# GpSimd's low-part subtractions in four instructions of 256 columns each

### What does this kernel compute?

```python
# x: (4, 512, 128); ctx_768: (4, 77, 96); 16 heads of 8; 8 experts of 512, the best 2 per token
x = x + _L0_xattn_ref(_layernorm(x), ctx_768, Wq, bq, Wkv, bkv, Wo, bo)   # softmax cross attention
x = x + _L0_ffn_ref(_layernorm(x), gate_w, wg, wu, wd)
# _L0_ffn_ref, for each token:
logits = x_flat @ gate_w.T
top_v, top_i = jax.lax.top_k(logits, 2)
probs = jax.nn.softmax(top_v)
hidden = jax.nn.silu(x_flat @ wge.T) * (x_flat @ wue.T)       # per expert
out = acc + we[:, None] * (hidden @ wde.T)
```

### Which lines change?

Each subtraction of GpSimd is issued as four instructions of 256 columns, one after another on the same engine; the last of them signals that the low part is complete. VectorE's subtractions stay whole.

```diff
+LOW_PARTS = 4
...
                 elif kind == "LP":
                     pool.wait_ge(s_whi[b], 1)
-                    pool.tensor_tensor(wlo[:, b], wgu_s[:, b % STAGED], whi[:, b].bitcast(F32), ALU.subtract).then_inc(s_wlo[b], 1)
+                    for n in range(LOW_PARTS):
+                        part = slice(2 * I // LOW_PARTS * n, 2 * I // LOW_PARTS * (n + 1))
+                        ins = pool.tensor_tensor(wlo[:, b, part], wgu_s[:, b % STAGED, part], whi[:, b, part].bitcast(F32), ALU.subtract)
+                    ins.then_inc(s_wlo[b], 1)
```

### What does the profiler show before the change?

How to read it: one execution, slowest core, us unless ns; L and a number is a source line. 1 busy time by engine, 2 the same in 40 slices (tenths; PEclk the granted TensorE clock), 3 DMA queues, 4 the chain that set the end, 5 groups by cost and what they waited for, 6 DMA issues and landing times.

```text
span 236.7 us, 5311 instructions
## 1 busy us (share of the span) xinstructions
PE 208.0 (88%) x1313; PEld 158.4 (67%) x1314; DVE 158.2 (67%) x590; ACT 118.0 (50%) x204; POOL 119.3 (50%) x142
## 2 busy tenths in 40 slices
PE   7999999999886998379999998899899999999900
PEld 7676464665543453258888886788788888888900
DVE  5687988788997378956968677444445455444472
ACT  2504775678793576444553443445444455545300
POOL 6397694550887078634576657633333333333330
PEclk9999999999997599959999999999999999999965
DMA  6170543544731961012121224311111111115534
GB/s 171 58 200 31 111 161 77 160 153 139 244 111 39 303 183 34 24 37 50 33 77 56 68 82 112 83 45 45 49 44 45 45 45 43 34 29 142 179 101 167
DMA packets 17316, 22.56 MB, mean 95 GB/s; under 512 B 3162, under 2 KB 10911, under 8 KB 17294
## 3 DMA queue, kind: packets, MB, share of 16 engines
q1 hardware_dynamic: 13752, 17.02, 25.8%
q0 software_dynamic: 2272, 4.24, 5.5%
q10 hardware_dynamic: 1270, 1.04, 1.3%
HBM read 12.60 MB, written 6.73 MB: 82 GB/s over the span
## 4 chain that ended last, share of the span: by engine, by line
PE 61%; DMA 13%; DVE 11%; issue 6%; POOL 4%; ACT 1%; SPq 1%; DVEq 0%; POOLq 0%; ACTq 0%
PE work L633 11%; PE st L611 6%; PE st L612 6%; PE st L613 6%; PE opv L704 5%; PE opv L621 5%; PE st L694 5%; DMA xb<-xg 4%; PE work L675 4%; DMA xg<-xs,row 3%; DVE nmx L1029 2%; POOL xg L516 2%; DMA wk_s<-wk_dram 2%; PE work L616 2%; PE work L583 2%
## 5 line engine op out<-in xcount | busy, mean ns | idle before, releaser
L526 POOL DMA_INDIRECT yr<-ysb,ridx x39 | 38.3, 981 | 61.5 <-DVE ysb L925 57.4
L516 POOL DMA_INDIRECT xg<-xs,row x32 | 31.4, 982 | 26.4 <-DVE xs L1103 11.8
L772 ACT ACTIVATE qt<-st 128x512 f32<-128x512 f32 x39 | 23.3, 598 | 42.8 <-PE st L613 42.7
L633 PE MATMUL work<-wd_s,xnT 128*128 x312 | 41.2, 276 | 0.0
L913 DVE TENSOR_TENSOR qs_odd<-work,qs_odd 128x128 fp32r<-128x128 f32 x39 | 11.4, 293 | 40.9 <-ACT qs_odd L776 39.5
L633 PEld LDWEIGHTS work<-wd_s,xnT 128*128 128x128 f32 x312 | 37.9, 192 | 0.1
L611 PE MATMUL st<-split,qs_odd 128*128 x78 | 34.7, 445 | 2.2 <-DVE qs_odd L913 1.2
L845 ACT ACTIVATE ex<-st 77x1024 f32<-77x1024 f32 x32 | 31.6, 1018 | 7.9 <-PE st L694 7.9
L612 PE MATMUL st<-split,qs_odd 128*128 x78 | 31.3, 401 | 0.0
L613 PE MATMUL st<-split,qs_odd 128*128 x78 | 31.3, 401 | 0.0
L1029 DVE TENSOR_REDUCE nmx<-work 128x4 f32<-128x308 f32 x64 | 27.2, 472 | 2.9 <-PE work L675 2.4
(11 more groups left out here) (170 smaller groups left out, 341.3 us busy)
## 6 DMA issues: line engine op xcount, KB each, us to landing
wgu_s<-wgu_dram SPq DMA_DIRECT2D x8, 512.0 KB, 4.0
xb<-xg SPq DMA_DIRECT2D x39, 65.0 KB, 1.8
wd_s<-wd_dram SPq DMA_DIRECT2D x8, 256.0 KB, 4.0
split<-qparts SPq DMA_DIRECT2D x8, 192.0 KB, 3.0
qs_odd<-qparts SPq DMA_DIRECT2D x8, 192.0 KB, 2.9
xs<-yr SPq DMA_DIRECT2D x3, 512.0 KB, 6.9
xb<-x_dram SPq DMA_DIRECT2D x4, 256.0 KB, 3.9
yr<-ysb,ridx POOLq DMA_INDIRECT x39, 2.2
```

The source lines that it names most:

```text
L516: pool.indirect_dma_start(out=xg, out_offset=bass.IndirectOffsetOnAxis(ap=row[:, t, k:k + 1], axis=0), in_=xs[:, t, k, :], in_offset=None) ...
L526: pool.indirect_dma_start(out=yr, out_offset=bass.IndirectOffsetOnAxis(ap=ridx[:, slot:slot + 1], axis=0), in_=ysb[:, slot, :], in_offset= ...
L633: last = nc.tensor.matmul(down_bank(c)[:, 0:D], hT[:, c % 2, P * n:P * n + P], wd_s[:, bass.ds(down_e, 1), D * n:D * n + D].rearrange("p a ...
L772: nc.scalar.activation(sg[:, c % 2, :], st[:, c % 2, :], ACT.Silu).then_inc(s_silu, 1)
```

### How fast was the old version?

| | |
|---|---|
| time, median of 3 runs | 237.92 us (237.09 to 238.55) |
| the profiled execution: its time, its span | 238.44 us, 236.7 us |
| mean granted TensorE clock | 0.943 |
| busy: TensorE, VectorE, ScalarE, GpSimd | 88%, 67%, 50%, 50% |
| chain that ended last: TensorE, DMA, VectorE, GpSimd | 61%, 13%, 11%, 4% |
| L562, GpSimd's subtraction (4 times) | 2350 / 2390 / 2859 ns (min, median, max) |
| L1041, VectorE's cast of the maxima (5 times) | 181 / 196 / 2682 ns (min, median, max) |

### What was expected?

The prediction took the chain around 70 us to run through VectorE, with TensorE waiting. Its gain, 1.1 + 0.5 x 3, about 2.6 us, less some lost in DMA waits, gave 235.6 us, between 232.0 and 238.0.

### Did it help?

New time over old: 0.9745, so faster.

The changed kernel takes 232.44 us (median of 4 runs, 231.63 to 232.99) against 238.24 us before (4 runs): a ratio of 0.9745, with a 95% interval of 0.9693 to 0.9796. The medians count every run, while the ratio is of the fast runs alone and leaves out a slower one of 240.94 us before the change, without which the median before is 237.92 us. The profiled execution has a span of 231.2 us against 236.7, and a mean granted TensorE clock of 0.971 against 0.943.

The account below looks back on a forecast made before the run.

Parts of the forecast that it names:

- The place: Around 70 us, VectorE's cast of the maxima, 2.69 us against a median of 196 ns, is held up by GpSimd's subtraction.
- The wait: At VectorE's cast, getting in after the first piece starts TensorE's transposes at about 71.7 us, not 72.80: about 1.1 us gained.
- a second wait: The small subtraction behind the cast may wait for one more piece, to about 71.5 us; without this, the gain is 1.8 us.
- the clock's term: A shorter TensorE idle stretch keeps the clock up, returning about 3 us from products up to 84 us; half a chance.
- the DMA waits of the tiles: At the tiles, some of the gain of about 2.6 us is lost in DMA waits; no separate size given.
- The added cost: On GpSimd, three more instructions each time, an estimated 0.1 to 0.3 us; no chain piece waits for the later low parts.
- the slower end: VectorE's own subtraction pushes GpSimd's last pieces and dispatches back 1 to 2 us; tiles start late, about 239.5 us in all.

### Why the prediction had the way right and the size wrong

The main cause: GpSimd's whole subtraction for expert 3 held VectorE's small cast for 2.69 us and left TensorE idle for 2.72 us, whereupon TensorE ran at half its clock (1.2 instead of 2.4 GHz) for about 10 us. In pieces, the idle time is 0.89 us and the clock stays at full speed. The traces put 1.83 us on the wait and 4.20 us on the clock, less 0.73 us by which the changed kernel's trace was late before the first subtraction; the measured time went from 238.24 to 232.44 us. The clock's part is shown by itself: with the subtractions left whole and TensorE's idle time filled with 24 useless transposes, the kernel took 233.04 us; with the pieces left in and TensorE alone held for 3.14 us, it took 239.77 us.

- **The place was right.** The forecast named the subtraction at 70 us and the cast that ends with it, and held the other three to be of no account. With pieces for that one alone the kernel took 233.2 us, with pieces for the other three alone 239.22 us, against 238.84 us before in the same comparison.
- **The wait was nearly right.** The forecast was 1.1 us, or 1.8 if a second wait fell away; it was 1.83. The cast was to come in after the first piece. It did not wait for that: it ended at 70.84 us (70.44 + 0.40), 0.15 us after GpSimd's indirect DMA, while the first piece is in the trace from 70.71 to 71.45 us. The small subtraction behind it took 0.68 us instead of 0.22 and ended at 71.55 us, 0.10 us after the first piece: by these times it waited for a piece, as forecast, but for the first and not the second. So the two together cost one piece, not two. That TensorE's transposes start at 71.70 us, where 71.7 was forecast, is luck, as the changed kernel was 0.73 us late before the cast.
- **The step that failed is the clock's term.** The forecast read the granted clock of 0.57 and 0.50 behind the idle stretch, gave its staying up half a chance, sized it at about 3 us without showing a sum, and entered 0.5 x 3 = 1.5 us into the time. The clock stayed up in the three traces in which TensorE's gap at this place was at most 0.89 us and fell in the three with gaps of 2.72 to 3.14 us (nothing between was run), and the stretch gave 4.20 us. An outcome with two separate cases was averaged to 235.6 us, a time that neither of them gives: by the forecast's own terms, from 237.92 us, they are 236.8 and 233.8 us. The size could be read before: eight products of 512 columns took 1.94 us at half clock, and eight of the same kind took 1.06 us at 50.95 us in the same trace, at full clock. From 73.40 to 83.54 us the chain held nothing but TensorE's work at half clock, so that up to half of it, 5 us, could come back (an estimate from these rows). The stretch from the transposes to the output projection took 14.28 us with the low clock and 10.08 without it.
- **That some of the gain is lost in the DMA waits of the tiles failed too.** From the projection to the first load of a tile it was 12.12 us before and 12.13 after, from there to the end 137.50 and 137.29. In both traces the chain runs from the attention through a dispatch of tokens (95.36 us before, 90.08 after) to that first load (99.20 and 93.91), so the tiles moved with the attention.
- **The added cost was larger than forecast, and nothing was lost by it.** GpSimd's four pieces took 3.82 us instead of 2.35, as VectorE's own low part got in between and the third piece took 1717 ns. The forecast of 0.1 to 0.3 us was for three more instructions alone; where nothing got in between, they cost 0.42 us (2.79 against 2.37). GpSimd's next dispatch of a batch of tokens, which needs their row numbers from VectorE, still started 0.80 us after these (0.81 before), with about 0.16 us to spare: GpSimd sat idle for 0.46 us ahead of it, against 0.30 us between most dispatches. So the slower end, in which late dispatches delay the tiles, did not come about. But GpSimd has hardly any slack left: its next step of the attention (rstd) started 0.89 us after its input was ready, because the dispatches went on until then (0.76 us with the subtractions whole and TensorE's idle time filled, so this comes with the faster attention), and only because it took 1.19 us instead of 1.96 did it end as long after its input as before (2.08 against 2.05 us).

The page "TensorE: Matmul & The Clock Gate" of the Trainium skill, section "HAM oscillation — how this bites in real kernels", says that a wait between bursts can throttle TensorE again, so that the next burst starts at half rate. The trace agrees in the main: a wait of 2.72 us was followed by a granted clock of 0.50, and one of 0.89 us by 1.00. The burst behind the wait did not start at half rate, though: TensorE took up work at 72.80 us, and the clock was 1.00 until 73.40 us and 0.50 from there.

### What carries over to other kernels?

Look at the granted clock behind each idle stretch of TensorE before costing a wait: here a wait of 2.7 us cost 1.8 us by itself and 4.2 us through the clock. A long instruction on GpSimd that shares its time with small VectorE instructions on the chain is worth issuing in pieces, even if GpSimd needs longer in all (3.82 against 2.35 us), as long as what waits for GpSimd has that much slack. Where the wait can't be shortened, useless work on TensorE can do most of the same good (233.04 us here), and where a forecast has two cases, name both times rather than the mean.

### What did the runs show of the hardware that was not expected?

- **Who gets in first.** With the subtraction whole, the cast's record starts 0.27 us ahead of it (69.71 and 69.98 us), while an indirect DMA of GpSimd is under way until 69.96, and yet the cast ends only with the subtraction (72.39 and 72.33 us). In pieces, with the same lead, the cast ends 0.15 us after the indirect DMA. Both hold in each of three traces, with leads of 0.27 or 0.28 us: the cast took 2.68 to 2.72 us with the subtraction whole and 0.40 us in pieces. The page "SBUF — State Buffer" of the Trainium skill, section "Who interferes with whom", says that a VectorE instruction in a mode with two ports, which a cast can enter, competes with GpSimd for the ports that both share: whoever issues first has them for the whole instruction, and the other is blocked. No row shows the mode of this cast. The blocking for a whole instruction agrees with the trace; the order by start does not follow from these records, and what decides it stays open.
- **How long the low clock lasted.** After a gap of 2.72 us, from 70.08 to 72.80 us, the clock was low for about 10 us although TensorE was busy all the time from 73 to 82 us: the granted clock was still 1.00 from 72.80 to 73.40 us, 0.57 from 73 to 76 us, 0.50 from 76 to 82, and 0.73 from 82 to 85.
- **A second one is left.** At the start of the tiles, TensorE is busy 1.36 of the 5 us from 90 to 95 us in the changed kernel, and the clock is 0.50 from 95 to 100 us; before the change it is 0.50 from 101 to 106 us. It was not touched here.
